# Other orders of rounds in two cross attention stages, and mask rows copied by transfers

### What does this kernel compute?

```python
# first layer, "latent": 4 heads of 64
xn = layernorm(ctx);  ln = layernorm(latents)
k, v = split(concat(xn @ Wkv.T, ln @ Wlkv.T));  q = ln @ Wq.T
attn = softmax(where(mask, rmsnorm(q) * 64**-0.5 @ rmsnorm(k).T, -max))
x = x + (attn @ v) @ Wo.T + bo
...
# second layer, "wide": 16 heads of 16
q = layernorm(x) @ Wq;  k = ctx @ Wk;  v = ctx @ Wv
attn = softmax(where(context_mask, q @ k.T * 16**-0.5, -max))
x = x + (attn @ v) @ Wo
```

### What does the change do?

In the latent stage three entries of ROUNDS move: Yn 3 from before B 6 to behind Xn 2, mred from behind Xn 2 to ahead of STn 2, and YAn 3 and YBn 3 from before Kn 0 to behind RSn 0. TensorE has nothing to do in any of these.

In the wide stage ROUNDS is written anew. Before, it goes in seven blocks, each with A and B by turns, then K or V, then two PV; now A, V, K and single PV are mixed, and B come in pairs. S 3 moves to the start of the round and Sn 2 to its end, Q2 and Qn come earlier, F2 later, Q1n ahead of the last B. FILLS gets for each write the sequence of its pair (behind) in place of constants, which serves the same waits in the new order.

The four rows of augk are no longer computed by GpSimd: SP copies them from mbias by four transfers of one row, at Q1, when mbias is done and the last B of the sequence two before is done; B waits for these transfers, and SP's load of the next mask waits for mbias in place of augk.

```diff
-                  ("B", 5), ("PV", 4), ("A", 2), ("Yn", 2), ("STn", 1), ("Xn", 1), ("KT", 3), ("YAn", 2), ("SEn", 1), ("YBn", 2), ("Yn", 3),
-                  ("B", 6), ("PV", 5), ("A", 3), ("AL", 0), ("STn", 2), ("Xn", 2), ("mred", 0), ("YAn", 3), ("SEn", 2), ("YBn", 3),
-                  ("Kn", 0), ("RSn", 0), ("PV", 6), ("M", 0), ("F0", 0)]
+                  ("B", 5), ("PV", 4), ("A", 2), ("Yn", 2), ("STn", 1), ("Xn", 1), ("KT", 3), ("YAn", 2), ("SEn", 1), ("YBn", 2),
+                  ("B", 6), ("PV", 5), ("A", 3), ("AL", 0), ("mred", 0), ("STn", 2), ("Xn", 2), ("Yn", 3), ("SEn", 2),
+                  ("Kn", 0), ("RSn", 0), ("YAn", 3), ("YBn", 3), ("PV", 6), ("M", 0), ("F0", 0)]
...
-        ROUNDS = [("Ln", 0), ("Ln", 1), ("A", 0), ("B", 0), ("A", 1), ("B", 1), ("A", 2), ("X", 2), ("K", 1), ("F1", 0), ("PV", 0),
-                  ("A", 3), ("B", 2), ("A", 4), ("B", 3), ("S", 3), ("K", 2), ("V0", 0), ("F2", 0), ("Q2", 0), ("PV", 1), ("PV", 2),
-                  ("A", 5), ("B", 4), ("A", 6), ("B", 5), ("A", 7), ("X", 3), ("V1", 0), ("V0", 1), ("PV", 3), ("PV", 4),
-                  ("A", 8), ("B", 6), ("A", 9), ("B", 7), ("A", 10), ("Sn", 0), ("K", 3), ("V1", 1), ("Qn", 0), ("PV", 5), ("PV", 6),
-                  ("A", 11), ("B", 8), ("A", 12), ("B", 9), ("Xn", 0), ("Sn", 1), ("V0", 2), ("V1", 2), ("PV", 7), ("PV", 8),
-                  ("A", 13), ("B", 10), ("A", 14), ("B", 11), ("A", 15), ("Sn", 2), ("V0", 3), ("V1", 3), ("mred", 0), ("PV", 9), ("PV", 10),
-                  ("B", 12), ("Q1n", 0), ("Xn", 1), ("Kn", 0), ("M", 0), ("PV", 11), ("PV", 12), ("F0", 0)]
+        ROUNDS = [("Ln", 0), ("Ln", 1), ("S", 3), ("A", 0), ("B", 0), ("A", 1), ("B", 1), ("A", 2), ("X", 2), ("V0", 0), ("A", 3),
+                  ("PV", 0), ("K", 1), ("F1", 0), ("Q2", 0), ("B", 2), ("B", 3), ("A", 4), ("X", 3), ("K", 2), ("PV", 1), ("V1", 0),
+                  ("A", 5), ("B", 4), ("B", 5), ("A", 6), ("PV", 2), ("A", 7), ("PV", 3), ("Qn", 0), ("PV", 4), ("A", 8), ("V0", 1),
+                  ("A", 9), ("B", 6), ("B", 7), ("A", 10), ("PV", 5), ("V1", 1), ("K", 3), ("PV", 6), ("A", 11), ("Sn", 0), ("B", 8),
+                  ("B", 9), ("A", 12), ("PV", 7), ("V0", 2), ("Sn", 1), ("V1", 2), ("B", 10), ("Xn", 0), ("A", 13), ("B", 11), ("PV", 8),
+                  ("F2", 0), ("A", 14), ("V0", 3), ("Xn", 1), ("Q1n", 0), ("A", 15), ("mred", 0), ("B", 12), ("PV", 9), ("PV", 10),
+                  ("V1", 3), ("Kn", 0), ("M", 0), ("PV", 11), ("PV", 12), ("Sn", 2), ("F0", 0)]
...
                 if kind == "Q2" and not last:
                     sp.wait_ge(sem("qs"), nth(n, 1, 0))
                     wait_apart(sp)
-                    sp.wait_ge(sem("augk"), nth(n, 4, 3))
+                    sp.wait_ge(sem("mbias"), nth(n, 1, 0))
                     wait_apart(sp)
                     load_small(n + 1)
+                if kind == "Q1":
+                    sp.wait_ge(sem("mbias"), nth(n, 1, 0))
+                    if not (isinstance(n, int) and n < 2):
+                        wait_apart(sp)
+                        sp.wait_ge(sem("s_ps"), (n - 1) * NPAIR)
+                    wait_apart(sp)
+                    for r in range(4):
+                        sp.dma_start(augk[32 * r:32 * r + 1, p, :], mbias[32 * r:32 * r + 1, p, :]).then_inc(sem(f"augk{p}"), 16)
...
-                    pool.wait_ge(sem("mbias"), nth(n, 1, 0))
-                    if not (isinstance(n, int) and n < 2):
-                        pool.wait_ge(sem("s_ps"), (n - 1) * NPAIR)
-                    wait_apart(pool)
-                    for k in range(4):
-                        r = 32 * k
-                        nc.gpsimd.tensor_scalar(augk[r:r + 1, p, :], mask8[r:r + 1, :], -1.0, some[r:r + 1, 1:2], ALU.add, ALU.mult).then_inc(sem("augk"), 1)
-                        pool.wait_ge(sem("augk"), nth(n, 4, k))
-                        wait_apart(pool)
...
-                        pe.wait_ge(sem("augk"), nth(n, 4, 3))
+                        pe.wait_ge(sem(f"augk{p}"), 32 * n - 32 * p + 64)
```

More of the change, by code:

```diff
@@ L1623, in wide_cross_attention, with behind @@
         turn = ROUNDS.index(("Kn", 0))
-        for kind, c in ROUNDS[turn:] + ROUNDS[:turn]:
+        def behind(kind, n):
+            return (-2 if kind in OF_B else -3 if kind in ("F1", "F2") else 0 if kind in OF_NEXT else -1) + (n < turn)
+        for at in range(turn, turn + len(ROUNDS)):
+            kind, c = ROUNDS[at % len(ROUNDS)]
+            d = behind(kind, at % len(ROUNDS))
             if kind in ("Kn", "K"):
-                FILLS += [(("K", c, o), "kf", 8, 2 * c + o, 0) for o in range(2)]
+                FILLS += [(("K", c, o), "kf", 8, 2 * c + o, d) for o in range(2)]
             elif kind == "V0":
-                FILLS += [(("V", c, 0), "val", 8, 2 * c, 0)]
+                FILLS += [(("V", c, 0), "val", 8, 2 * c, d)]
             elif kind == "V1":
-                FILLS += [(("V", c, 1), "val", 8, 2 * c + 1, 0)]
+                FILLS += [(("V", c, 1), "val", 8, 2 * c + 1, d)]
             elif kind == "A":
-                FILLS += [((kind, c, o), "maxed", 32, 2 * c + o, 0) for o in range(2)]
+                FILLS += [((kind, c, o), "maxed", 32, 2 * c + o, d) for o in range(2)]
             elif kind == "M":
-                FILLS += [((kind, c, 0), "augq", 1, 0, -1)]
+                FILLS += [((kind, c, 0), "augq", 1, 0, d)]
             elif kind == "F1":
-                FILLS += [((kind, c, 0), "lden", 1, 0, -2)]
+                FILLS += [((kind, c, 0), "lden", 1, 0, d)]
         while len(FILLS) % len(ring):
```

### Where does the old version spend its time?

How to read it: one execution, slowest core, us unless ns; L and a number is a source line. 1 busy time by engine, 2 the same in 40 slices (tenths; PEclk the granted TensorE clock), 3 DMA queues, 4 the chain that set the end, 5 groups by cost and what they waited for, 6 DMA issues and landing times. The chain is left out here.

```text
span 3733.4 us, 103978 instructions
## 1 busy us (share of the span) xinstructions
PE 3021.3 (81%) x36990; PEld 2577.0 (69%) x36990; DVE 2553.5 (68%) x7510; ACT 1931.4 (52%) x4178; POOL 788.9 (21%) x849
## 2 busy tenths in 40 slices
PE   3349999999999995666539999999999999944398
PEld 3338888888888884445427878888788888733266
DVE  5558888888888882676647777777777777646311
ACT  1136666666766662333215666666666666622121
POOL 0222333233332320000031221222122212100123
PEclk8669999999999996777659999999999999966599
DMA  2132323323232312000011111111111111031471
GB/s 63 47 90 79 84 80 82 84 79 83 79 85 81 84 36 70 12 23 23 12 45 38 41 42 41 40 44 40 40 41 44 40 40 43 18 121 56 153 206 23
DMA packets 246318, 226.61 MB, mean 61 GB/s; under 512 B 80068, under 2 KB 239077, under 8 KB 245680
## 3 DMA queue, kind: packets, MB, share of 16 engines
q1 hardware_dynamic: 232480, 208.39, 20.3%
q0 software_dynamic: 13328, 11.56, 1.0%
HBM read 187.00 MB, written 33.42 MB: 59 GB/s over the span
## 5 line engine op out<-in xcount | busy, mean ns | idle before, releaser
L1867 ACT ACTIVATE xb_P<-xb_sc 124x1024 f32<-124x1024 f32 (+1 forms) x416 | 405.6, 1023 | 426.8 <-PE xb_sc L1959 426.8
L2029 DVE CUSTOM_DVE_ANT_0 xb_junk<-xb_ring,xb_mbias 128x372 bf16<-128x372 f32 (+2 forms) x1024 | 526.0, 571 | 99.3 <-PE xb_ring L1936 95.0
L1936 PE MATMUL xb_ring<-xb_khi,xb_qhi 32*128 32x372 f32 (+2 forms) x1024 | 404.0, 439 | 45.7 <-DVE xb_kf L2014 16.8
L879 PE MATMUL xa_acc<-xa_raw,xa_P 124*128 124x193 f32 x1664 | 315.6, 330 | 7.2 <-ACT xa_P L754 7.2
L1959 PE MATMUL xb_sc<-xb_qs,xb_kf 32*124 32x128 f32 x6656 | 317.3, 271 | 0.0
L2014 DVE COPY xb_kf<-xb_ring 128x372 f32<-128x372 f32 (+2 forms) x256 | 138.6, 571 | 244.3 <-ACT xb_khi L1831 239.2
L1907 PE MATMUL xb_ring<-xb_xst,xb_whi 128*128 128x372 f32 (+2 forms) x768 | 262.8, 369 | 43.8 <-DVE xb_xst L2008 38.0
L1907 PE MATMUL xb_ring<-xb_whi,xb_xst 128*124 128x256 f32 (+1 forms) x1248 | 284.4, 291 | 3.1 <-DVE xb_maxes L2029 0.6
L1936 PEld LDWEIGHTS xb_ring<-xb_khi,xb_qhi 32*128 32x128 f32 x1024 | 180.7, 183 | 152.9 <-DVE xb_maxes L2029 57.7
L1959 PEld LDWEIGHTS xb_sc<-xb_qs,xb_kf 32*124 32x124 f32 x6656 | 282.7, 182 | 0.0
L879 PEld LDWEIGHTS xa_acc<-xa_raw,xa_P 124*128 124x128 f32 x1664 | 266.4, 189 | 18.5 <-ACT xa_P L754 12.4
(11 more groups left out here) (433 smaller groups left out, 7783.1 us busy)
## 6 DMA issues: line engine op xcount, KB each, us to landing
xa_raw<-in_ctx SPq DMA_DIRECT2D x64, 279.0 KB
ex_w<-in_W SPq DMA_DIRECT2D x16, 1024.0 KB, 11.5
xa_raw<-in_ctx SPq DMA_DIRECT2D x32, 372.0 KB
xa_xTr<-in_ctxT SPq DMA_DIRECT2D x64, 186.0 KB
xb_raw<-in_ctxT SPq DMA_DIRECT2D x64, 186.0 KB, 2.5
xa_xTr<-in_ctxT SPq DMA_DIRECT2D x32, 248.0 KB, 2.8
xb_raw<-in_ctxT SPq DMA_DIRECT2D x32, 248.0 KB
xa_mask<-in_mask SPq DMA_DIRECT2D x32, 200.1 KB
```

The source lines that it names most:

```text
L879: i = nc.tensor.matmul(acc[:, o, :], w, raw[0:KEYS, t3, t, :], start=t == 0 and o == 0, stop=t == NKT - 1, skip_group_check=True)
L1867: nc.scalar.activation(P[0:w, pbuf(t, p), :].rearrange("p (r n) -> p r n", r=4), sc[0:w, :, half], ACT.Exp).then_inc(sem("exped"), 1)
L1936: i = nc.tensor.matmul(bank[:, 0:w], qhi[r, p, o, 128 * s:128 * s + 128], khi[r, p, o, k0:k0 + w], start=True, stop=True)
L2029: v.tensor_tensor_reduce(out=junk[:, k, 0:w], in0=ring[f % 3][:, 0:w], in1=mbias[:, p, k0:k0 + w], scale=1.0, scalar=-3.0e38, op0=ALU.add, ...
```

### What were the times without the change?

| | us |
|---|---|
| median of 3 runs | 3732.11 (3730.59 to 3732.14) |
| the profiled execution | 3735.25 |
| its span, first to last instruction | 3733.4 |
| TensorE busy | 3021.3 (81%) |
| VectorE busy | 2553.5 (68%) |
| ScalarE busy | 1931.4 (52%) |
| GpSimd busy | 788.9 (21%) |

### What was predicted before the run?

TensorE's work plus its waits was taken to bound each round, so reordering wins only waits. From 3735.25 us, latent stage -26 and wide stage -33 give 3676; less 3.1, 3673, range 3610 to 3735.

### What happened to the run time?

Faster: a run takes 3.2% less time than it did.

The changed kernel takes 3613.98 us (median of four runs, 3610.80 to 3615.96), against 3732.05 for the kernel before: a ratio of 0.9684, interval 0.9667 to 0.9701, or 118 us less. The prediction was 3673 with a range of 3610 to 3735. Its direction was right and both stages gain, as it said, but the gain is twice the forecast 59. The profiled execution took 3615.93, against 3735.25 for the one of the kernel before.

The account below looks back on a forecast made before the run.

Parts of the forecast that it names:

- YBn 3: Latent stage: its two small VectorE passes delay khat by an estimated 0.35 us, so KT 0 waits 0.35 longer per round.
- Kn 0's 1.2: Latent stage: with Yn 3 later, Kn 0's 1.2 us wait per round goes; 0.85 of it stays won.
- Wide stage, mask copies: Wide stage: SP transfers replace four GpSimd passes; counted as nothing, ends 0.1 us per round to either side.
- Wide stage, waits that go: Wide stage: TensorE's 5.5 us of waits per round fall to 2.7, so 2.8 goes (ends 0 and 5.6).
- A 10: Wide stage: it waits for V0 1's copy, queued behind Qn 0 on ScalarE; 0 to 1.4 us late, 0.7 taken.
- the short ones at A 5, A 7, A 9, V0 1 and A 14: Wide stage: short waits that remain in the new order, 0.7 us together per round (at most 1.4).
- lone pairs: Wide stage: four pairs of A no longer run beside a B, adding 0.4 us per round (0 to 0.9).
- Changes of shape: Wide stage: TensorE's shape changes rise from 21 to 30 per round, adding 1.65 us, 1.3 after hiding.
- the new changes cost 0.33 each: Rival, wide stage: eleven new-kind shape changes at 0.33 us, unhidden, lengthen the round by 1.6; 3754 us, chance 0.14.
- the wide stage pays back exactly what it wins: Rival: wide-stage gains and costs cancel, only the latent stage gains 26 us; 3706 us, chance 0.17.
- The third rival: Waits fall as forecast, nearly all shape changes hide: wide round -2.8 us, latent stage -30; 3618 us, chance 0.15.
- Both waits only move: Rival, both stages: waits turn up elsewhere, at KT 0 and A 10, so no change; 3732 us, chance 0.06.

Follow-up runs that it names:

- e1: The kernel before with only the latent stage's new order; wide stage and mask copies as before: 3694.25 us, ratio 0.9904.
- e3: The kernel before with only the four mask rows moved from GpSimd to SP transfers, all orders as before: 3723.32 us, ratio 0.9980.
- e6: The changed kernel with VectorE's wide-stage maximum pass over a quarter of its columns and scores scaled by 1/64: 3554.89 us, ratio 0.9529.
- e5: The kernel before with VectorE's wide-stage maximum pass over a quarter of its columns and scores scaled by 1/64: 3629.03 us, ratio 0.9727.
- e7: The changed kernel with PV 9 to 12 interleaved with V1 3, Kn 0 and M, four more shape changes per wide round: 3627.33 us, ratio 0.9724.
- e2: The kernel before with only the wide stage's new order, GpSimd still making the mask rows: 3657.64 us, ratio 0.9803.
- e9: The changed kernel with ST 3 moved ahead of KT 0 and SE 3 ahead of K 2 in the latent stage: 3680.52 us, ratio 0.9865.
- e10: The changed kernel with V0 0 moved ahead of A 2 in the wide round's first group: 3663.76 us, ratio 0.9824.
- e12: The changed kernel with ST 3 and, straight behind it, SE 3 both moved ahead of KT 0 and R 1: 3628.47 us, ratio 0.9721.

### Why was the prediction right, and where its sizes were off?

**Latent stage: right, at the good end of its bounds.** It had said that Kn 0's 1.2 goes and 0.35 comes back at KT 0, -26 (0 to -37). Measured: -36 in the rounds, 35 by e1. The 1.2 goes; the term that was mis-sized is YBn 3, forecast as 0.35 on khat's way, 0.15 by the rows, and none of it reached KT 0: khat starts 9.22 after Kn 0 (654.22 to 663.44), and 9.20 before. It didn't because L61 ends with GpSimd's pass in either kernel, which the prediction had not seen: 0.15 per round, some 5 us, is luck. The copy of M's result isn't late either, as nothing of B 0 waits for it in the list.

**Wide stage, mask copies: nothing in the rounds, right** (e3: 1256.1 against 1256.2). The stage's start was not in the forecast: 4.5 us there, of which 2.6 are seen ahead of the first K, where VectorE's operations no longer run beside GpSimd's passes.

**Wide stage, waits that go: the mechanism right, the gain too small because too much was left standing.** Forecast: 5.5 less 2.7 that stay, 2.8 per round. The three flagged waits of the first group (1.06) and K 1's (0.40) came as forecast (1.0 and 0.3). The term that failed is the rest of the 2.7: A 10 was given 0.7 and waits for nothing, because SP's eight transfers took 3.83 in place of the 6.31 assumed, and the short ones at A 5, A 7, A 9, V0 1 and A 14, given 0.7, are gone but for single short ones (V0 3 waits 0.18 in the round looked at). Flagged waits for the maximum are 31.9 / (790 / 38.2) = 1.5 per round now (the list is a little over half of what it was, where half or less was forecast), and e6's shorter passes win 1.7. So 1.5 to 1.7 stays where 2.7 was forecast. That is 1.0 to 1.2 less, and the round gained 1.2 more than forecast (2.3 in place of 1.1).

How much went in all is less certain: the 2.3 of net gain plus what the edit added, which is 1.0 by e5 and e6 and 2.1 by the forecast's own prices with nothing hidden (1.65, and 0.4 for the lone pairs, which no run shows alone). That makes 3.3 to 4.4, and with what stays 4.8 to 6.1 of waits in the old order. The 5.5 that was read from the lengths of the groups (with an estimate of 0.45 in each group that no row shows) lies within that, the 4.2 of the flagged waits below it.

**Changes of shape: about right.** Forecast: nine more, 1.65 before hiding, 1.3 after, and 0.4 for lone pairs. e5 and e6 give about 1.0 or somewhat more for both together. By e7 a change out of PV or into it is 0.11, and by the row one into strips is 0.20, around the 0.15 taken for the new kinds. The rule of the Trainium skill that a change of mode drains TensorE ("TensorEngine Tiling (Array Packing)", Key Properties) agrees with the rows that end in "issue", 43.0 us in 790. At the 0.26 that the prediction took for all nine it would have been 2.3; e7 refutes that size for the changes at PV, and the 1.0 speaks against it for the whole.

**The rivals.** That the new changes cost 0.33 each falls with e7 for those out of PV and with the row's 0.20 for those into strips; that the wide stage pays back exactly what it wins falls with e2. The third rival's time (3618) is the nearest to the measured one, but its sum leaves out the 0.4 for lone pairs (with it, 3630), and the measured time holds 4 to 7 us of the stage's start that no rival had. Its reason, that nearly all changes hide, can't be refuted by the flagged waits alone, since 4.2 less 1.5 is close to its 2.8; against it are e7, where four more changes cost 0.45, and the 1.0 between e5 and e6. "Both waits only move" is wrong for this change; in e9 and e10 the waits did move, and grew.

### What carries over to other kernels?

Where VectorE sets the length of a group and TensorE's other work can be put between, an order that spreads its requests wins: measure the group's length against TensorE's own need, since the list of waits leaves the short ones out. But before an entry moves, follow the ring of banks: the bank that it takes must be read out by an engine that isn't itself behind that entry's successors, or the wait comes back larger. In a stage with two engines that are busy for 90% or more, sum the other engine's work per round too: a move on TensorE can shift two engines onto each other and lengthen that. And before a loss is put down to waits alone, compare the granted clock of the rounds.

### What did the runs show of the hardware that was not expected?

- VectorE's small operation on 124x12 (L962) lasted 1.02 us beside a GpSimd copy that had started 0.02 before it, and 0.18 where it started 0.05 ahead of such a copy; its length became GpSimd's 1.01. Over a window of 860 us the mean of its 72 instances went from 174 to 454 ns between the kernel after and e12, since one in three of them met the copy.
- In e9 TensorE's granted clock fell to the 1.2 GHz level 0.1 to 1.2 us behind the end of a wait of 1.76 us in 17 of 31 rounds, and these rounds lasted about 38.3 in place of 36.6, in a stage where TensorE is otherwise busy nearly all the time.
- VectorE's cut of the context lasted 1.98 beside GpSimd's pass over a single row and 0.67 alone: a pass of one partition slows a neighbour as a full one does (the first of the three, beside the 128-row pass for mbias, took 1.87).
- Eight transfers of one kind by SP took 6.31 in one round before, 4.51 in the next, and 3.83 after: no price for them can be read from a single round.
